# A graph network: the stage between attention and the first batch norm, written out over its seven groups and overlapped

**Profile.** How to read it: one execution, slowest core, us unless ns; L and a number is a source line. 1 busy time by engine, 2 the same in 40 slices (tenths; PEclk the granted TensorE clock), 3 DMA queues, 4 the chain that set the end, 5 groups by cost and what they waited for, 6 DMA issues and landing times.

```text
span 4824.4 us, 66043 instructions
## 1 busy us (share of the span) xinstructions
PE 3134.7 (65%) x17742; PEld 2173.0 (45%) x17743; DVE 2787.5 (58%) x6105; ACT 1245.5 (26%) x2573; POOL 1783.4 (37%) x1964
## 2 busy tenths in 40 slices
PE   0021455548898775577777777755536998489986
PEld 0011233333344774466666666643314555355543
DVE  8998999991002996566666666655562002620037
ACT  0001455540001442244444444432210001200023
POOL 3777777777400000277777777700000000000000
PEclk9999755559999998678887777766668999699998
DMA  4332577779997771122222222320005663146610
GB/s 116 94 108 83 171 249 248 248 252 240 252 198 174 202 203 46 52 77 76 75 75 75 75 75 74 73 21 11 8 15 170 197 198 98 67 160 200 200 61 19
DMA packets 674621, 607.53 MB, mean 126 GB/s; under 512 B 347482, under 2 KB 611839, under 8 KB 668040
## 3 DMA queue, kind: packets, MB, share of 16 engines
q1 hardware_dynamic: 284804, 303.11, 21.4%
q10 hardware_dynamic: 317828, 158.22, 12.3%
q0 software_dynamic: 71936, 145.53, 11.1%
HBM read 370.25 MB, written 159.44 MB: 110 GB/s over the span
## 4 chain that ended last, share of the span: by engine, by line
PE 42%; DVE 32%; issue 14%; DVEq 4%; DMA 4%; ACT 2%; POOL 1%; ACTq 0%; SPq 0%; POOLq 0%
PE ps L1761 16%; PE ps L1907 7%; PE ps L1795 6%; DMA att<-atab 4%; DVE arena L878 3%; DVE big L878 3%; DVE arena L1115 3%; PE ps L1667 2%; PE ps L1659 2%; PE ps L1842 2%; PE ps L1886 2%; DVE arena L800 2%; PE ps L1652 2%; DVE big L753 1%; DVE bns L789 1%
## 5 line engine op out<-in xcount | busy, mean ns | idle before, releaser
L579 POOL DMA_INDIRECT arena<-ky_table,idx x590 | 577.4, 979 | 918.0 <-issue 880.2
L632 POOL DMA_INDIRECT payload<-arena,sidx x830 | 808.7, 974 | 257.2 <-issue 189.3
L1761 PE MATMUL ps<-arena 128*128 128x385 bf16 (+1 forms) x2450 | 422.9, 328 | 56.3 <-DVE st L1314 32.4
L1795 PE MATMUL ps<-att,arena 128*128 128x512 bf16 (+1 forms) x1911 | 403.6, 373 | 58.9 <-DMA att<-atab 57.6
L1761 PE MATMUL ps<-arena,big 128*128 128x385 bf16 (+1 forms) x2352 | 402.7, 326 | 0.0
L1157 DVE TENSOR_TENSOR big<-big,ps 128x193 f32 x792 | 281.9, 356 | 182.3 <-PE ps L1907 85.4
L1652 PE MATMUL ps<-cst,arena 128*128 128x128 f32 (+1 forms) x588 | 133.5, 389 | 364.5 <-DVE arena L800 118.1
L1377 ACT ACTIVATE att<-ps 128x784 bf16<-128x784 f32 x392 | 301.6, 821 | 249.9 <-PE ps L1747 249.9
L1377 ACT ACTIVATE arena<-ps 128x1280 f32<-128x1280 bf16 (+3 forms) x229 | 180.6, 799 | 718.3 <-PE ps L2010 442.7
L1907 PE MATMUL ps<-arena 128*128 128x193 f32 x1180 | 357.8, 452 | 1.7 <-DVE big L1157 1.6
L1761 PEld LDWEIGHTS ps<-arena 128*128 128x128 bf16 x2450 | 239.7, 98 | 223.6 <-issue 37.2
(11 more groups left out here) (311 smaller groups left out, 4950.5 us busy)
## 6 DMA issues: line engine op xcount, KB each, us to landing
arena<-atab SPq DMA_DIRECT2D x98, 800.0 KB, 4.3
atab<-att ACTq DMA_DIRECT2D x49, 1568.0 KB, 5.8
big<-atab SPq DMA_DIRECT2D x98, 768.0 KB, 4.3
arena<-payload SPq DMA_DIRECT2D x88, 655.0 KB, 4.5
arena<-in_edge_attr SPq DMA_DIRECT2D x83, 640.0 KB, 4.9
payload<-arena,sidx POOLq DMA_INDIRECT x831
arena<-ky_table,idx POOLq DMA_INDIRECT x590
ky_table<-arena SPq DMA_DIRECT2D x7, 672.0 KB, 3.5
```

The lines of the kernel that those rows point to most:

```text
L579: pool.indirect_dma_start(out=to, out_offset=None, in_=table, in_offset=bass.IndirectOffsetOnAxis(ap=idx[:, k:k + 1], axis=0)).then_inc(s_ ...
L632: pool.indirect_dma_start(out=payload, out_offset=bass.IndirectOffsetOnAxis(ap=sidx[:, h * BT + k:h * BT + k + 1], axis=0), in_=ring[:, h ...
L1761: ins = m.matmul(ps[:, i * 512:i * 512 + w], pieces[i][q][:, h, :], hspw[:, k, 0:w], start=k == 0, stop=k == NB - 1)
L1795: ins = m.matmul(ps[:, lo:hi_], hsp[:, b, s_, :], turned[i % PB][:, lo:hi_], start=b == 0 and s_ == 0, stop=b == NB - 1 and s_ == 2)
```

**Starting point.**

- time, median of 3 runs: 4825.6 us (4824.74 to 4828.51)
- the profiled execution: 4826.27 us, span 4824.4 us
- PE busy: 3134.7 us (65%)
- DVE busy: 2787.5 us (58%)
- ACT busy: 1245.5 us (26%)
- POOL busy: 1783.4 us (37%)
- granted TensorE clock, mean: 0.825

**Task.**

```python
# layer 0, attention: e = tanh(q[src] + k[dst]); alpha is exp(e @ Wphi), normalized over src
vmsg = alpha[:, None] * ((Xn @ Wy_w + Wy_b)[dst] + (e @ We_w + We_b))
X = X + segment_sum(vmsg, src, num_segments=n)
Xn = layernorm(X, ln3_g, ln3_b)
L0 = X + relu(Xn @ ffn_w1 + ffn_b1) @ ffn_w2 + ffn_b2
x = x + L0
h = maximum(_layernorm(x, axis=-1), 0.0)
# layer 1: v_e is the mean of the edge features over src
out = concatenate([h, v_e, u[batch]], axis=1)
out = relu(out @ W0.T + b0)        # then the first batch norm over all nodes
```

**Change tried.** The loop over the groups is unrolled in all four engines, and the work of neighbouring groups is interleaved. DVE does the attention part of group t + 1 (`attended`) before the FFN part of group t (`fed`); PE does the edge part of group t + 1 and the `W0` product of group t - 2 before the FFN of group t, and turns the input of group t - 1 behind it. Tiles and PSUM areas get fixed roles so that two groups can be under way, and the loads of `x` alternate between two tiles and two semaphores.

The edge terms are turned by PE straight from `acc_a`, with the column of the weight sums as a 65th row, and `We` has the bias `We_b` as its 65th row, so that the product holds the bias. `ffn_b2` is added by a matmul of a row of ones with the row of the bias, into the same PSUM sum. The ReLU of the normalized input moves from DVE to ACT's copy out of PSUM, the residual is summed in `xs` itself and no longer copied there, and the factor 1 / (sum of weights) is worked out once for all nodes. Both norms of the stage take a whole group at once, no longer halves.

```diff
+        xgs = [arena[:, A_KY + i * GW:A_KY + (i + 1) * GW] for i in range(2)]
+        turned_e, turned_n, sum_n, norm_n, norm_x = temps[0], temps[1], temps[2], temps[3], temps[4]
+        hidden_n, means_e = temps[5:7], [temps[7], q_f[:, 0:GW]]
+        turned_x, turned_m = q_f[:, GW:2 * GW], q_f[:, 2 * GW:3 * GW]
...
+        turns2 = [("u", 0)]
+        for t in range(NG):
+            turns2 += [("u", t + 1)] * (t + 1 < NG) + [("n", t)] + [("x", t - 1)] * (t > 0)
+        turns2.append(("x", NG - 1))
+        def turn2(kind, t, q):
+            return turns2.index((kind, t)) * 2 + q + 1
+        def read_e(t):
+            return max(2 * t, 1)
+        def read_f(t):
+            return min(2 * t + 3, 2 * NG)
...
-            with sp.Fori(0, NG) as t:
-                sp.wait_ge(S["zeroed"], 2)
-                sp.wait_ge(S["n2_x"], t * 2 + 2)
-                sp.dma_start(g3(xgrp), x[:, bass.ds(t * GB, GB), :]).then_inc(S["n2_xg"], 16)
+            sp.wait_ge(S["zeroed"], 2)
+            for t in range(NG):
+                if t > 1:
+                    sp.wait_ge(S["n2_x"], 2 + t - 1)
+                sp.dma_start(g3(xgs[t % 2]), x[:, t * GB:(t + 1) * GB, :]).then_inc(S[("n2_xg", "n2_xh")[t % 2]], 16)
...
-            v.tensor_tensor(col[:, 2:3], psC[:, 0:1], w_("b0"), ALU.add).then_inc(S["n2_ubc"], 1)
-            with dve.Fori(0, NG) as t:
-                chain.loop(t, 4 + 2 * (5 + 3) + 2 * (4 + 4))
-                T = temps
-                gs = bass.ds(t * GB, GB)
-                chain(v.tensor_tensor(st[:, 40:40 + GB], acc_a[:, gs, AGW - 1], endt[:, gs], ALU.mult))
-                chain(v.tensor_scalar(st[:, 48:48 + GB], st[:, 40:40 + GB], 1e-9, None, ALU.add))
-                chain(v.reciprocal(st[:, 40:40 + GB], st[:, 48:48 + GB]))
-                chain(v.tensor_tensor(st[:, 48:48 + GB], st[:, 40:40 + GB], endt[:, gs], ALU.mult))
-                for q in range(2):
-                    lo, hi_ = HALVES[q]
-                    g, hg = at(t, q), hst[:, at(t, q), :]
-                    chain(v.tensor_tensor(c3(T[3], q), over(r_("We_b"), size(q)), along(acc_a[:, g, AGW - 1], D), ALU.mult))
-                    dve.wait_ge(S["n2_we"], t * 2 + (q + 1))
-                    chain(v.tensor_tensor(c3(T[2], q), c3(psB, q), acc_a[:, g, 0:D], ALU.add))
-                    chain(v.tensor_tensor(cols(T[2], q), cols(T[2], q), cols(T[3], q), ALU.add))
-                    chain(v.tensor_tensor(c3(T[2], q), c3(T[2], q), along(st[:, 48 + lo:48 + hi_], D), ALU.mult))
-                    chain(v.tensor_tensor(hg, hg, c3(T[2], q), ALU.add))
-                    norm(t * 4 + (4 * NG + q), hg, c3(T[4], q), lo, size(q), "n2_z")
-                for q in range(2):
-                    lo, hi_ = HALVES[q]
-                    g, hg = at(t, q), hst[:, at(t, q), :]
-                    v.tensor_tensor(c3(T[7], q), att3[:, g, 0:D], along(tt[:, g], D), ALU.mult)
-                    dve.wait_ge(S["n2_ffn"], t * 2 + (q + 1))
-                    chain(v.tensor_tensor(c3(T[2], q), c3(psA, q), over(r_("ffn_b2"), size(q)), ALU.add))
-                    chain(v.tensor_tensor(c3(T[2], q), c3(T[2], q), hg, ALU.add))
-                    dve.wait_ge(S["n2_xg"], t * 16 + 16)
-                    chain(v.tensor_tensor(cols(T[2], q), cols(T[2], q), cols(xgrp, q), ALU.add))
-                    norm(t * 4 + (4 * NG + 2 + q), c3(T[2], q), c3(T[4], q), lo, size(q))
-                    v.tensor_scalar(cols(T[4], q), cols(T[4], q), 0.0, None, ALU.max).then_inc(S["n2_x"], 1)
-                for q in range(2):
-                    chain(v.tensor_copy(xs[:, at(t, q), :], c3(T[2], q)))
-            chain.end(NG)
+            v.tensor_tensor(col[:, 2:3], psC[:, 0:1], w_("b0"), ALU.add).then_inc(S["n2_sc"], 1)
+            chain(v.tensor_tensor(tm1[:, :], acc_a[:, :, AGW - 1], endt[:, :], ALU.mult))
+            chain(v.tensor_scalar(tm1[:, :], tm1[:, :], 1e-9, None, ALU.add))
+            chain(v.reciprocal(tm1[:, :], tm1[:, :]))
+            chain(v.tensor_tensor(tm1[:, :], tm1[:, :], endt[:, :], ALU.mult))
+            def attended(t, turn):
+                gs = slice(t * GB, (t + 1) * GB)
+                hg = hst[:, gs, :]
+                for q in range(2):
+                    dve.wait_ge(S["n2_we"], t * 2 + q + 1)
+                    ins = v.tensor_tensor(c3(sum_n, q), c3(psC, q), acc_a[:, at(t, q), 0:D], ALU.add)
+                ins.then_inc(S["n2_rd"], 1)
+                if t > 1:
+                    dve.wait_ge(S["n2_T"], turn2("x", t - 2, 1))
+                v.tensor_tensor(g3(means_e[t % 2]), att3[:, gs, 0:D], along(tt[:, gs], D), ALU.mult)
+                dve.wait_ge(S["n2_rd"], read_e(t))
+                chain(v.tensor_tensor(g3(sum_n), g3(sum_n), along(tm1[:, gs], D), ALU.mult))
+                chain(v.tensor_tensor(hg, hg, g3(sum_n), ALU.add))
+                if t:
+                    dve.wait_ge(S["n2_T"], turn2("n", t - 1, 1))
+                norm(turn, hg, g3(norm_n), done="n2_z")
+            def fed(t, turn):
+                gs = slice(t * GB, (t + 1) * GB)
+                xg = xs[:, gs, :]
+                for q in range(2):
+                    dve.wait_ge(S["n2_ffn"], t * 2 + q + 1)
+                    ins = v.tensor_tensor(xs[:, at(t, q), :], c3(psA, q), hst[:, at(t, q), :], ALU.add)
+                ins.then_inc(S["n2_rd"], 1)
+                dve.wait_ge(S["n2_rd"], read_f(t))
+                dve.wait_ge(S[("n2_xg", "n2_xh")[t % 2]], t // 2 * 16 + 16)
+                chain(v.tensor_tensor(xg, xg, g3(xgs[t % 2]), ALU.add))
+                if t:
+                    dve.wait_ge(S["n2_T"], turn2("x", t - 1, 1))
+                norm(turn, xg, g3(norm_x), done="n2_x")
+            attended(0, 4 * NG)
+            for t in range(NG):
+                if t + 1 < NG:
+                    attended(t + 1, 4 * NG + t * 2 + 1)
+                fed(t, 4 * NG + min(t * 2 + 2, 2 * NG - 1))
...
-            act.wait_ge(S["n2_ubc"], 1)
-            with act.Fori(0, NG) as t:
-                T = temps
-                act.wait_ge(S["n2_o0"], t * 2 + 2)
-                for q in range(2):
-                    lo, hi_ = HALVES[q]
-                    ue = T[0][:, lo * ATTN:hi_ * ATTN].rearrange("p (b d) -> p b d", d=ATTN)
-                    copy(ue, acc_a[:, at(t, q), D:D + ATTN]).then_inc(S["n2_ue"], 1)
-                for q in range(2):
-                    act.wait_ge(S["n2_T"], t * 6 + (q + 1))
-                    copy(cols(T[1][0:ATTN, :], q), cols(psA[0:ATTN, :], q)).then_inc(S["n2_Tc"], 1)
-                stds(t * 4 + 4 * NG)
-                for q in range(2):
-                    act.wait_ge(S["n2_T"], t * 6 + (q + 3))
-                    a.activation(cols(T[1], q), cols(psA, q), ACT.Identity, bias=w_("ln3_b"), scale=w_("ln3_g"))\
-                        .then_inc(S["n2_Tc"], 1)
-                for q in range(2):
-                    act.wait_ge(S["n2_hid"], t * 2 + (q + 1))
+            act.wait_ge(S["n2_sc"], 2)
+            def edge_turned(t):
+                for q in range(2):
+                    act.wait_ge(S["n2_T"], turn2("u", t, q))
+                    copy(cols(turned_e[0:ATTN + 1, :], q), cols(psC[0:ATTN + 1, :], q)).then_inc(S["n2_Tc"], 1)
+            def node_turned(t):
+                for q in range(2):
+                    act.wait_ge(S["n2_T"], turn2("n", t, q))
+                    a.activation(cols(turned_n, q), cols(psB[:, 1024:], q), ACT.Identity, bias=w_("ln3_b"),
+                                 scale=w_("ln3_g")).then_inc(S["n2_Tc"], 1)
+            def hidden(t):
+                for q in range(2):
+                    act.wait_ge(S["n2_hid"], t * 2 + q + 1)
+                    if t:
+                        act.wait_ge(S["n2_ffn"], (t - 1) * 2 + q + 1)
                     for k in range(2):
-                        ins = a.activation(cols(T[5 + k], q), cols(psB[:, 1024 * k:], q), ACT.Relu,
+                        ins = a.activation(cols(hidden_n[k], q), cols(psB[:, 1024 * k:], q), ACT.Relu,
                                            bias=w_("ffn_b1", k, k + 1))
                     ins.then_inc(S["n2_relu"], 1)
-                stds(t * 4 + (4 * NG + 2))
-                for q in range(2):
-                    act.wait_ge(S["n2_T"], t * 6 + (q + 5))
-                    copy(cols(T[0], q), cols(psA, q))
-                    copy(cols(T[1], q), cols(psC, q)).then_inc(S["n2_Tc"], 1)
-                for q in range(2):
-                    act.wait_ge(S["n2_o0"], t * 2 + (q + 3))
-                    a.activation(h_f[:, bass.ds(t * GW + HALVES[q][0] * P, size(q) * P)], cols(psB, q), ACT.Relu,
+            def input_turned(t):
+                for q in range(2):
+                    act.wait_ge(S["n2_T"], turn2("x", t, q))
+                    a.activation(cols(turned_x, q), cols(psB, q), ACT.Relu)
+                    copy(cols(turned_m, q), cols(psB[:, 1024:], q)).then_inc(S["n2_Tc"], 1)
+            def layer_out(t):
+                for q in range(2):
```

(150 more changed lines are left out.)

**Effect.** The edit saved 2.8% of the run time.

| | before | after |
|---|---|---|
| time, median | 4827.06 us (4 runs) | 4693.81 us (4692.58 to 4697.09, 4 runs) |
| ratio after / before | | 0.9719, 95% interval 0.9704 to 0.9735 |
| span of the profiled execution | 4824.4 us | 4691.6 us |
| the stage, first operation behind attention to last ReLU of the layer | 315.4 us | 182.5 us |
| TensorE clock granted in the stage | 0.65 | 0.87 |

The kernel is 133 us faster, and the stage alone is 132.9 us shorter. The forecast was 4708 us, 14 us above the measured time, which lies in its range.

A forecast was written before the change was run, and what follows sets the result against it. Latency, not work, was taken to bound the stage: 43 us of fill, five loops of 25.5 and 22 to 25 of drain give near 195 us against some 312, 117 less, so 4708 us (8 in 10: 4680 to 4742).

The forecast's parts named there:

- as PE gets denser: In the loop over groups: 24 us at a high clock, about 30 at the low one, taken as 25.5.
- about 6 us per group off DVE's 22.9: DVE in the stage: bias passes, ReLU, residual copy and four tiny operations go, about 6 us per group; 17 stay.
- the seven one-row products: PE, per group: the matmuls added for the FFN bias, claimed to add 1.7 to 3.4 us.
- the second FFN product: PE's piece of the loop, the second FFN product with its bias, put at 5 us.
- the wait that closes it: DVE's next attention part may write its means only once PE has turned the input of two groups before.
- The length of the loop: Sum of the pieces from means to turning: 24 us at a high clock, about 30 at the low, taken as 25.5.
- DVE piece of 9 us: First piece of the loop: means, scale, add, statistics, root and scaling, 9 us.
- the hidden ReLU: ACT's piece of the loop within the FFN, put at 1.5 to 2.5 us.
- the turning: Last piece of the loop, PE turning a group's input behind the FFN, put at 2 to 3 us.
- FFN-side additions and statistics on DVE: Second piece of the loop: FFN-side add, x add and statistics, 5.5 us.
- Fill and drain: Ends of the stage: about 43 us until the first input is turned, 22 to 25 us after the five loops.
- The way to slower: In-order waits chain the engines as before, added products cost 7 x 3.4 us: 4849 us; slower by over 0.2%, chance 0.02.

**Why the time came out as it did.**

**The main cause is the overlap of the groups.** It was measured twice, by runs of the new code with the groups one after the other and overlapped. One pair has DVE's work as before the change. The other has the change's lean work: fewer passes on DVE, and both biases added by PE's products.

| stage, us | one group after the other | overlapped |
|---|---|---|
| with the work that the change took off DVE | 272.7 | 169.4 |
| with the change's lean work (the overlapped one is the change) | 289.0 | 182.5 |
| kernel before (rolled loop, halves) | 315.4 | |

Overlapping takes 103.3 us out of the stage in one row and 106.5 in the other, of the 132.9 us that the whole change gives. The kernel went from 4785.6 to 4675.9 us in the first row and from 4796.4 to 4693.8 in the second. DVE is busy for 15 us per group in both lean forms; one after the other it gets them done in 40.7 us, overlapped in 23.8. The reason given ahead of the run was this one: nothing was full, DVE idled 10.0 and 7.0 us per group for two products (16.3 together in the mean of the seven groups), and the work of a neighbouring group fits there. It held.

A higher clock of TensorE comes with the overlap, and the forecast had counted on that ("as PE gets denser"). It is the smaller share. PE ran the same 604 instructions in 134.1 us one after the other and in 124.5 overlapped, at a granted clock of 0.74 and 0.82; with the lean work the same 702 took 171.7 and 150.0 us, at 0.71 and 0.87. So at most about 10 of the 103.3 us and 22 of the 106.5 are PE's own time, an estimate from these rows; the rest is waiting.

**The second part is the new code of a single group, 42.7 us**, the difference between the kernel before and the new code with the groups one after the other and DVE's work put back. Where most of it lies shows between the end of the `W0` product and the next group's first pass of DVE. The kernel before, then the run (start, us, engine, line, operation, idle before it and its releaser):

```profile
3273.16 1.13 PE L1667 MATMUL ps<-arena,wts 128*128 128x384 f32 x3
...
3275.03 1.28 ACT L1377 ACT_TABLE_LOAD   x1
...
3280.81 0.69 DVE L1208 TENSOR_TENSOR arena<-ps,big 128x512 f32<-128x512 f32 x1 [10.03 <-PE ps L1659]
```

```profile
3301.80 3.27 PE L1711 MATMUL ps<-arena,wts 128*128 128x512 f32 x8
...
3307.49 1.16 DVE L1226 TENSOR_TENSOR arena<-ps,big 128x512 f32<-128x512 f32 x2 [7.23 <-PE ps L1703]
```

Before, the next group's edge product could be read 6.5 us after the `W0` product ended (3274.3 to 3280.8 us): ACT's last ReLU, a load of an activation table of 1.28 us, ACT's copy, PE's turning, the product at the low clock in 3.35 us. In the run, PE turns straight from the accumulator and there is no table load, and DVE reads 2.4 us after the end of the `W0` product (3305.1 to 3307.5 us). That is 4.1 of the 6.1 us per group. The whole edge product took 1.82 us instead of 3.35. Over the whole stage PE needed 134.1 us for the 604 instructions for which it had needed 162.1, at a granted clock of 0.74 instead of 0.65. DVE was busy for 146.4 us instead of 168.1, as its passes take whole groups and the tiny operations are merged. What each of these gives is not separated, nor what the unrolling gives by itself. The forecast has no term for this part; it names only the tiny operations.

**The third part, biases on PE and fewer DVE passes, works against the change as a whole**: 289.0 against 272.7 us one after the other, 182.5 against 169.4 us overlapped. The forecast counted about 6 us per group off DVE's 22.9. The rows show 7.9: 3.4 by whole groups and merged tiny operations (22.9 to 19.5 us busy), 4.5 by the fewer passes (19.5 to 15.0). In the change these 4.5 us shorten nothing that can be seen, since DVE has a wait of 7.3 us in every loop; no run has the bias products on PE with the passes put back, so this is argued and not shown. The forecast counted 1.7 to 3.4 us for the seven one-row products, and 5 us for the second FFN product with them. Measured are 7.4 us with and 3.4 us without, so 4.1 us, and they lie on the loop. With the FFN bias alone given back to DVE, a pass of 1.09 us, the loop fell from 23.8 to 20.5 us, the stage from 182.5 to 162.7 and the kernel to 4670.97 us (0.9683, 0.9667 to 0.9699, of the kernel before). With that bias on DVE the fewer passes do count: four of them put back as well, 3.4 us of DVE per group, the loop was 21.6 us and the stage 169.4. One group after the other the fewer passes seem to count too: seven times 4.1 us for the bias products is 29 us, and the stage is only 16.3 us longer, which leaves an estimated 12 us for the passes. The second FFN product with its bias is the term of the sum that was mis-sized. The Trainium skill says, in "TensorE: Matmul & The Clock Gate", section "LDWEIGHTS (loading the stationary operand)", that loading weights for few rows takes as long as for 128, since the columns count. The trace agrees: two loads of one row take 0.29 us, four of 128 rows 0.52 us, 145 and 130 ns each. That does not explain all of it: 42 instructions at 0.12 us each would take 5.0 us and not 7.4. What makes the mixed stream slower is open.

**The loop.** The forecast named the wait that closes it: DVE may write the means of a group's edge features only when PE has turned the input of two groups before. The wait is there, 7.3 us five times. With a third tile for the means it was gone, and the loop fell from 23.8 to 19.7 us where the clock stayed up. The length of the loop was forecast as 24 us at a high clock, taken as 25.5, and is 23.8 at a granted clock of 0.93. The sum hit partly by luck, as its errors cancel. Its DVE piece of 9 us was 8.2; the hidden ReLU (1.5 to 2.5) and the turning (2 to 3) were 1.4 and 1.7; its FFN-side additions and statistics on DVE, 5.5 us, are not what the chain goes through, but the turning and the first FFN product beside them (3291.4 to 3296.4 us, 5.0 us); and the second FFN product was 2.4 us too short.

**Fill and drain.** From the first turning to the turning of the first input 43 us were forecast, and it took 48 (3188.05 to 3235.8 us). ACT's square root for the norm of group 1 stood in its queue behind the hidden ReLU of group 0 and the edge copy of group 2, which PE turns only behind the FFN of group 0. Its input was there at 3208.7 us, and it ran at 3217.8, right behind that copy. The timeline shows DVE waiting for that root, in the kernel after:

```profile
3218.04 0.20 DVE L820 RECIPROCAL nrm<-nrm 128x7 f32<-128x7 f32 x1 [9.38 <-ACT nrm L1412]
```

The drain was forecast at 22 to 25 us and took 11.3 (3354.9 to 3366.2 us). The last group's FFN product lies already in the fifth loop and was probably counted twice; the forecast doesn't list the pieces of its drain. The drain was too long by 12, the fill too short by 5, and the five loops too long by 8 (127.5 us against 119.1): the stage was forecast at 195 us from its first turning and took 178.2.

**The way to slower** supposed that in-order waits make a chain as long as before. Some of them do bind, the wait for the square root and the wait for the means, but they mostly stop DVE while PE is busy, not both at once: PE is busy for 20.2 us of a loop of 23.8, where it was 21.7 of 43.

**What to carry to other kernels.**

Where two engines hand a tile back and forth and each idles about half of the time, interleave neighbouring tiles first, and read the new wait that closes the loop before sparing any engine work: here overlap gave 103 to 107 us of the stage, while fewer passes on DVE together with the bias products that they brought to PE cost 13 to 16. With the FFN bias on DVE, and so without the one-row products, the other four passes that were spared gave 6.7 us. A bias added by a matmul of one row is not free: among 128-row matmuls it cost 4.1 us per group on the engine that had become the busiest one, where a vector pass beside a wait is busy for 1.1. After every such change the engine that has slack may be another; ask again which one work should be moved to.

**What the runs showed of the hardware that was not expected.**

- One-row products slow the stream by more than their count: 28 f32 matmul instructions of 128 columns took 3.36 us (0.12 us each), and with 14 one-row ones between them all 42 took 7.4 us (0.18 us each), at a granted clock of 1.00 with and without them. The 14 matmuls of 65 rows of an edge product, all alike, took 1.73 us (0.12 us each).
- The clock of TensorE fell to the lower of its two levels (1.2 GHz, granted 0.50) in the middle of a stretch in which it hardly idled. In the run with the third tile PE had been at 1.00 for some 40 us, idled 0.54 us before 3265.05 and 0.67 us before 3268.99, and fell at about 3271.5 us while it ran the second FFN product with its one-row products. It stayed low for over 10 us with no idle time at all, and the product took 11.2 instead of 7.4 us. Two other loops of this run have the same instructions and the same short gaps (0.54 and 0.66, 0.54 and 0.67 us) and kept the clock. A load of `x` ran as the clock fell, but such a load also ran at 3230 to 3240 and 3250 to 3260 us (48 GB/s in either), where the clock stayed at 1.00. What set it off is open. The windows, in that run:

```profile
3260.00:3265.00 5.00, 4.51 (x28) 3.26 (x26) 4.24 (x11) 2.60 (x7) 0.00 (x0) 1.00 0.00 0
3265.00:3270.00 5.00, 4.28 (x14) 2.25 (x14) 4.43 (x24) 2.86 (x6) 0.00 (x0) 1.00 0.01 2
3270.00:3275.00 5.00, 5.00 (x21) 3.85 (x21) 4.79 (x9) 0.00 (x0) 0.00 (x0) 0.64 0.32 92
3275.00:3280.00 5.00, 5.00 (x18) 3.83 (x17) 1.42 (x12) 0.00 (x0) 0.00 (x0) 0.50 0.00 0
3280.00:3285.00 5.00, 5.00 (x24) 4.83 (x23) 0.00 (x0) 2.58 (x6) 0.00 (x0) 0.50 0.00 0
3285.00:3290.00 5.00, 5.00 (x27) 3.49 (x27) 4.24 (x11) 1.80 (x4) 0.00 (x0) 1.00 0.01 3
```
